# First pair of the dense stage: magnitude sums in a row, the row of sums ahead of two context loads, ternary chunks from the first value product on, two weight splits later

## The edit

Magnitudes are summed behind jobs 3 to 14 without a gap. The sum over the chunks (`magnitude_sums`) stands on DVE ahead of job 15, `("down", 0, 1, 0)`, in place of job 18, `("v", 1, 0, 0)`. SP sends the row of sums and fetches it back ahead of the loads of context tiles 2 and 3, which now stand behind the first two reloaded chunks. The twelve ternary chunks stand two places earlier: the first ahead of job 18, the second ahead of job 19, `("turn", 1, 1, 0)`, the last two ahead of the first two "up" jobs of feed-forward 1. The splits of the weights v and o come behind jobs 11 and 14 in place of 10 and 11.

```diff
-        SUM_AFTER = [3, 4, 5, 6, 8, 9, 10, 11, 12, 13, 14, 16]
-        MAKE_BEFORE = [("s", 1, 0, 0), ("k", 1, 1, 0), ("q", 1, 1, 0), ("v", 1, 1, 0), ("s", 1, 1, 0), ("av", 1, 0, 0),
-                       ("wo", 1, 0, 0), ("wo", 1, 1, 0), ("up", 2, 0, 0), ("up", 2, 0, 1), ("up", 2, 0, 2), ("up", 2, 0, 3)]
-
-        SPLIT_AFTER = {8: "k", 9: "q", 10: "v", 11: "o"}
+        SUM_AFTER = list(range(3, 15))
+        MAKE_BEFORE = [("v", 1, 0, 0), ("turn", 1, 1, 0), ("s", 1, 0, 0), ("k", 1, 1, 0), ("q", 1, 1, 0), ("v", 1, 1, 0),
+                       ("s", 1, 1, 0), ("av", 1, 0, 0), ("wo", 1, 0, 0), ("wo", 1, 1, 0), ("up", 2, 0, 0), ("up", 2, 0, 1)]
+
+        SPLIT_AFTER = {8: "k", 9: "q", 11: "v", 14: "o"}
...
-                load_context(0, 2)
-                load_context(0, 3)
                 sp.wait_ge(rows_summed, 1)
...
                 for n in range(CHUNKS):
+                    if n == 2:
+                        load_context(0, 2)
+                        load_context(0, 3)
                     load_chunk(n, True)
...
-                    if isinstance(it, int) and it == 0 and job == ("v", 1, 0, 0):
+                    if isinstance(it, int) and it == 0 and job == ("down", 0, 1, 0):
                         magnitude_sums()
```

## The program it belongs to

```python
def _quantize(w):
    gamma = jnp.mean(jnp.abs(w))
    return jnp.clip(jnp.round(w / (gamma + EPS)), -1.0, 1.0)

def _bitlinear(x, w):
    return jnp.matmul(x, _quantize(w).T)

x = x + attention_0(layernorm(x), ctx)
x = x + nf4_ffn(layernorm(x), w1, w2, w3)          # ffn 0
x = x + cached_attention(layernorm(x), ctx, wq, wk, wv, wo)   # attention 1
x1, x2 = _bitlinear(layernorm(x), w1), _bitlinear(layernorm(x), w2)
x = x + _bitlinear(jax.nn.sigmoid(x1) * x2, w3)    # ffn 1
```

## The kernel as it stood

| | us |
|---|---|
| median of 3 runs (lowest to highest) | 1412.87 (1411.78 to 1416.72) |
| the profiled execution's own time | 1417.31 |
| its span in the profile | 1415.4 |
| PE busy in the span | 1309.3 (93%) |
| DVE busy | 1008.6 (71%) |
| ACT busy | 650.4 (46%) |
| mean granted TensorE clock | 0.973 of full speed |
| first pair of the dense block, on PE | 649.78 to about 849.7 |

### One profiled run, no edit

One profiled execution on the slowest core, in us unless ns is written; L12 is line 12 of the kernel. 1 busy time (PEld: TensorE's weight loads), 2 busy tenths in 40 slices (PEclk: granted clock), 3 DMA queues, 4 the chain that ended last, 5 costly groups with the idle time before them and its releaser, 6 DMA issues.

```text
span 1415.4 us, 23319 instructions
## 1 busy us (share of the span) xinstructions
PE 1309.3 (93%) x9113; PEld 755.8 (53%) x9142; DVE 1008.6 (71%) x1523; ACT 650.4 (46%) x941; POOL 296.4 (21%) x473
## 2 busy tenths in 40 slices
PE   5798879999999999978999999999999999999998
PEld 2343422232232232226677667777767867777776
DVE  8999889889889898864868846635466444675353
ACT  5675648888888888861643111131112311112210
POOL 1018436556556454200000000000000000000000
PEclk9999979999999999978999999999999999999999
DMA  6300222342433332145543201100020000101000
GB/s 197 118 19 16 87 66 69 130 119 79 130 111 113 120 99 87 55 149 205 171 129 125 62 31 60 31 1 1 31 62 15 16 1 31 61 1 31 1 1 31
DMA packets 78038, 101.23 MB, mean 72 GB/s; under 512 B 14679, under 2 KB 51647, under 8 KB 77927
## 3 DMA queue, kind: packets, MB, share of 16 engines
q1 hardware_dynamic: 75879, 99.43, 22.2%
q0 software_dynamic: 2048, 0.27, 0.1%
HBM read 78.07 MB, written 21.34 MB: 70 GB/s over the span
## 4 chain that ended last, share of the span: by engine, by line
PE 42%; DVE 8%; DMA 2%; issue 1%; ACT 1%; POOL 1%; POOLq 0%; DVEq 0%; SPq 0%; ACTq 0%
PE double L1822 13%; PE double L1836 11%; PE double L1848 6%; PE double L1901 3%; PE double L1869 3%; PE double L1858 3%; PE double L1888 1%; PE double L1806 1%; DVE stats L2009 1%; DVE hid L2056 1%; DMA x_early<-scr_x 1%; DVE gate L2054 1%; DMA out_x<-x_early 1%; DVE x_early L2025 1%; POOL rstd L1995 1%
## 5 line engine op out<-in xcount | busy, mean ns | idle before, releaser
L1050 ACT ACTIVATE prob<-level,head_scale 128x512 f32<-128x512 f32 x512 | 319.8, 682 | 74.3 <-PE level L948 72.7
L1410 DVE TENSOR_REDUCE nmx<-level 128x2 f32<-128x1024 f32 x256 | 304.9, 1219 | 41.7 <-PE level L938 40.5
L1934 ACT ACTIVATE th<-double 128x512 f32<-128x512 f32 x96 | 53.9, 561 | 385.9 <-PE double L1822 212.0
L948 PE MATMUL level<-stacks 59*128 59x512 f16 x512 | 177.4, 392 | 10.5 <-ACT prob L1050 9.6
L938 PE MATMUL level<-stacks 57*128 57x512 f16 x512 | 146.8, 392 | 15.0 <-DVE nmx L1410 12.4
L1995 POOL TENSOR_TENSOR rstd<-meanvar,halfpow 128x2 f32<-128x2 f32 x22 | 15.2, 691 | 689.8 <-DVE meanvar L2015 689.8
L1822 PE MATMUL double<-x_parts,f0w 128*128 128x256 f16 x1408 | 156.6, 274 | 1.6 <-PEq L522 1.6
L1822 PE MATMUL double<-x_parts,f1w 128*128 128x256 f16 x1408 | 155.2, 273 | 1.3 <-DVE hid L2056 1.3
L374 PE MATMUL level<-prob,x_parts 128*128 128x448 bf16 (+1 forms) x527 | 122.5, 386 | 36.0 <-ACT prob L326 16.0
L1822 PEld LDWEIGHTS double<-x_parts,f0w 128*128 128x128 bf16 x1408 | 138.5, 98 | 20.2 <-issue 2.0
L1822 PEld LDWEIGHTS double<-x_parts,f1w 128*128 128x128 bf16 x1408 | 137.6, 98 | 19.4 <-DVE hid L2056 1.6
(11 more groups left out here) (257 smaller groups left out, 1873.8 us busy)
## 6 DMA issues: line engine op xcount, KB each, us to landing
stacks<-scr_q SPq DMA_DIRECT2D x64, 96.0 KB
stacks<-scr_k SPq DMA_DIRECT2D x64, 96.0 KB
hid<-in_f1w1t SPq DMA_DIRECT2D x8, 704.0 KB, 6.1
hid<-in_f1w2t SPq DMA_DIRECT2D x8, 704.0 KB, 4.3
inputs<-in_x SPq DMA_DIRECT2D x8, 512.0 KB, 8.6
inputs<-in_ctx SPq DMA_DIRECT2D x8, 512.0 KB, 7.9
scr_q<-splits SPq DMA_DIRECT2D x16, 256.0 KB, 2.5
scr_k<-splits SPq DMA_DIRECT2D x16, 256.0 KB, 2.2
```

Source lines behind the costliest of these rows:

```text
L948: nc.tensor.matmul(pB[n % 2], Ks[rows, g, j // 2, P * c:P * (c + 1)], Qs[rows, g, j // 2, :], start=True, stop=True).then_inc(s["b_pe"], 1)
L1050: nc.scalar.activation(prob[:, c, j, :], pB[(64 * b + 16 * g + 4 * c + j) % 2], ACT.Exp, scale=hscale[:, 10:11]).then_inc(s["exp_done"], 1)
L1410: nc.vector.tensor_reduce(nmx[:, g % 2, :, half, tt], pA[(32 * b + 8 * g + u // 2) % 2], AX.X, ALU.max, negate=True).then_inc(s["max_done" ...
L1934: y = nc.scalar.activation(th[:, 0:m, :], src[:, 0:m, 0:S], ACT.Tanh, scale=0.5 / XS)
```

## Timing with the edit

Run time stayed within half a per cent, down by 0.24%.

Over 20 runs of each, the kernel after took 1411.24 us (median; 1406.33 to 1416.93) and the kernel before 1414.98 us (1411.78 to 1421.73). The ratio is 0.9976 with a 95% interval of 0.9965 to 0.9987. So the change is worth about 3.4 us (0.0024 x 1415), between 1.8 and 5.0.

The account below looks back on a forecast made before the run. PE sets the pace in the dense stage and stands only where DVE falls behind. The terms -5.1 - 0.5 + 3.3 sum to -2.3 us, giving 1410.6 us, range 1406.0 to 1416.0 us.

Parts of the forecast that it names:

- 5.1 us gained: Down product of feed-forward 1: two of four ternary chunks leave, so its 3.4 us wait and 1.7 us of slow clock go.
- 0.5 us gained: Down product of feed-forward 0: two later weight splits free DVE earlier, less ACT's magnitude chunk ahead of the splits; 0.5 us.
- 3.3 us lost: Attention: DVE's low part of job 19 ends later, so the second half's key product starts 2 us late, perhaps slow; 2 to 3.7.
- strongest rival: Attention: DVE's backlog stays, PE waits three or four times, 8 us, ending at 1416 us; slower by over 0.3%: chance 0.14.

## Afterwards

### Why the prediction came out right

The time forecast was 1410.6 us against 1411.24 measured, and a gain of 2.3 us against 3.4 (1.8 to 5.0). That the time came so near is in part luck: it was counted from 1412.87 us, the median of three runs, and over 20 runs the kernel before took 1414.98; this error and the gain that was counted too small nearly cancel. The sum had three terms: 5.1 us gained, 0.5 us gained, 3.3 us lost. In the profiled executions they are 5.03 us gained, 2.86 us gained and 2.48 us lost. The first and the last held in mechanism and about in size; the middle one was mis-sized.

**Main cause, two ternary chunks fewer ahead of the up jobs of feed-forward 1.** The forecast was that the 3.40 us wait of its down product and the slow clock behind it would go, 5.1 us. Measured in feed-forward 1 from the first up product to the second up block, the kernel went from 34.61 to 29.58 us, 5.03 us. With the four chunks back ahead of those jobs the stretch took 34.64 us and the kernel 1.0018 of the time of the kernel before (0.9997 to 1.0038) in place of 0.9976 (0.9965 to 0.9987). This stretch was the same within 0.03 us in three executions with four chunks there (34.61, 34.61, 34.64) and within 0.01 us in three with two (29.58, 29.58, 29.59). This is the gain that every trace shows; the other two terms nearly cancel (2.86 us gained, 2.48 lost).

**The cost in attention.** The forecast was that two chunks and the later residual would push DVE's low part of the second half's transpose past the moment PE wants it, 2 us, or 3.7 with a slow clock, 3.3 counted. PE now waits 2.32 us there at full clock, and the stretch up to it grew by 2.48 us. With all chunks at their old places that growth was gone (21.78 us against 21.77 before); with only the splits put back the wait was 1.41 us, so the chunks make the wait and the later splits lengthen it by 0.91. With the second chunk alone moved behind the transpose the wait was gone too, but 1.45 us came back at the next scores. So the mechanism held, and the wait was about the size forecast. What was over-sized in this trace is the clock: 1.3 of the 3.3 us were for a slow product that the profiled execution did not have. With the chunks put back in the up jobs, the same key product waited 2.67 us and did run slow (6.86 us at 0.76), though up to there that kernel is the kernel after. So the slow clock does happen; how often, no run tells.

**The down product of feed-forward 0.** The forecast gave the later splits of v and o 0.5 us, with a loss from the magnitude chunk that ACT has ahead of the splits. That is the term that was mis-sized: from the second up block of feed-forward 0 to the first key product of attention the profiled kernel became 2.86 us shorter, 1.45 us of it wait (2.57 to 1.12) and 1.41 us clock (10.97 to 9.56 us for the product).

The forecast read the wait as one behind four splits. DVE's rows show three ahead of what PE waits for; the split of o starts when that piece is written, so moving it cannot shorten this wait. The kernel before:

```profile
702.72 0.75 DVE L2049 SCALAR_TENSOR_TENSOR hid<-hv,hid_scale,hid 128x512 f16<-128x512 f32 x1
703.39 2.35 DVE L2087 SCALAR_TENSOR_TENSOR w1o<-att,att_scales,w1o 128x2048 f16<-128x2048 f32 x1
```

The kernel after, where the split of v has gone behind the piece that PE waits for:

```profile
694.70 0.69 DVE L2047 SCALAR_TENSOR_TENSOR gate<-th,double 128x512 f32<-128x512 f32 x1 [0.72 <-ACT th L1935]
...
697.95 2.35 DVE L2088 SCALAR_TENSOR_TENSOR w1v<-att,att_scales,w1v 128x2048 f16<-128x2048 f32 x1 [0.53 <-ACT w1v L1950]
```

So one split less, about 2.3 us, stands ahead of the wait, and 0.7 us of it comes back because DVE now waits for ACT there; about 1.5 us remain, beside the 1.45 measured. The loss that the forecast charged for ACT's magnitude chunk did not occur in this execution: DVE had no idle time ahead of the split of k. It is real where chunks land late. With sums and splits as in the change and all ternary chunks at their old places, the same instructions up to there gave a wait of 2.35 us and a stretch of 34.40 us in place of 30.93; with the old splits beside the new sums DVE waited 0.95 us at the split of k and PE 3.39 us. And the forecast left out that a shorter wait can give the clock back as well, which is half of the 2.86 us.

**The way to the other side.** The forecast's strongest rival was that DVE's backlog would make PE wait three or four times in attention, 8 us in all. It waited once, 2.32 us (two short waits of 0.33 and 0.65 us stood there before the change too, as 0.17 and 0.66); from the second half's key product to the end of attention the kernel took 45.70 us against 45.83 before.

**Traces against times.** The stretches of the two profiles sum to 5.66 us, the times to 3.4 with an upper bound of 5.0. The profiled execution of the kernel after was the second quickest of 20, so its stretches may flatter the change. The stretch of feed-forward 0 is the likely place: it took 30.70 to 30.95 us in three executions with the change's sums and splits, and 34.40 us in a fourth. How often it is long in unprofiled runs no run tells, so this is argued and not shown.

### What to carry to other kernels

Look for the place where the pacing engine waits, and ask what extra work stands ahead of that wait on the engine it waits for: 2 x 2.6 us of VectorE work taken from there gave 5.0 us (3.4 of wait, nearly all the rest TensorE's clock behind it), while the same work in a place with 1.1 us of slack cost 2.5. Work that can stand anywhere in a list belongs where the pacing engine has its next input long before it needs it; the slack there can be read from the trace before the change is made. Read in the rows, too, which instruction ends the wait: work that stands behind it in the list, as the split of o did here, costs that wait nothing. Where one profile differs from another by more than the times do, compare stretches between fixed points of the program, and profile the same instructions several times before a term of 3 us is believed.

### What the runs showed of the hardware

Two waits of nearly equal length went different ways with TensorE's granted clock. Behind 2.32 us of waiting the key product ran at 1.00; behind 2.35 us, in the run with all ternary chunks at their old places, a down product ran at 0.85 and took 11.19 in place of 9.5 us. In that run PE had also waited 0.39 us one product earlier; no run tells whether that made the difference. All other waits of 2.57 to 3.40 us ahead of these products were followed by 0.76 to 0.85, those of 0.9 to 1.7 us by products of the usual length. Within one such product of the kernel before (703.75 to 714.72, 0.84 over the whole), the granted clock stands at 0.50 in one stretch and at 1.00 in a later one:

```profile
704.75:706.75 2.00, 2.00 (x7) 0.66 (x5) 1.97 (x3) 0.76 (x2) 0.00 (x0) 0.50 0.09 11
707.75:714.70 6.95, 6.95 (x34) 3.14 (x32) 4.68 (x7) 6.08 (x8) 0.00 (x0) 1.00 0.53 175
```

The loss is 1.4 to 1.7 us each time (10.97 against 9.56 us, 6.86 against 5.24, 10.96 against 9.28) and comes on top of the wait. The Trainium skill (TensorE: Matmul & The Clock Gate, "What's actually happening") lists two states of the clock, 1.2 GHz when idle and 2.4 GHz when busy. These rows agree: 0.50 and 1.00 of full speed are those two levels, and the 0.84 over the whole product is a mean of them.

The runs also show a spread in the landing times of loads that are issued in the same order: ACT's idle time for two neighbouring chunks was 1.21 and 0.31 us in one execution and 2.17 and 1.68 us in another, and with the clock behind it that moved one stretch by 3.5 us (30.93 against 34.40).
